# Second outer gated layer: one more chunk as a whole 32-bit product, the back half's transposes one chunk later, and the front half's roundings grouped

**Profiler page.** The page is one execution under the profiler, slowest core; times in us unless marked ns, Lnnn a source line. Parts: engine busy times, 40 slices in busy tenths (PEclk is TensorE's granted clock), DMA queues, the critical chain, the costliest instruction groups (busy, mean ns, idle before and its releaser), DMA issues.

```text
span 140.9 us, 3216 instructions; the slowest of 8 cores (139.5 to 140.9 us)
## 1 busy us (share of the span) xinstructions
PE 129.5 (92%) x918; PEld 97.2 (69%) x918; DVE 84.3 (60%) x213; ACT 88.0 (63%) x197; POOL 35.9 (26%) x64
## 2 busy tenths in 40 slices
PE   4999879999979999999999999996899979999992
PEld 1358579999945675666557565553599758999991
DVE  1618886463498899899848926125575767452011
ACT  4026898842378899688729759862552168996420
POOL 6308750000446350015105115402200134100000
PEclk9999999999999999999999999999999999999999
DMA  2976304440200000000000000000000000000002
GB/s 79 212 213 185 135 5 99 99 141 5 74 0 2 0 5 2 0 0 0 7 0 0 0 0 5 0 5 2 0 0 0 5 0 7 0 5 5 5 0 74
DMA packets 2612, 4.84 MB, mean 34 GB/s; under 512 B 672, under 2 KB 1056, under 8 KB 2592
## 3 DMA queue, kind: packets, MB, share of 16 engines
q1 hardware_dynamic: 2448, 4.56, 12.0%
q10 hardware_dynamic: 144, 0.01, 0.1%
HBM read 4.30 MB, written 0.26 MB: 32 GB/s over the span
## 4 chain that ended last, share of the span: by engine, by line
PE 80%; DVE 6%; issue 6%; ACT 4%; POOL 1%; DVEq 0%; ACTq 0%; POOLq 0%
PE psum L413 22%; PE psum L933 9%; PE psum L893 9%; PE psum L447 8%; PE psum L729 6%; PE psum L967 6%; PE psum L301 4%; PE psum L310 4%; PE psum L895 3%; PE psum L856 3%; ACT place L334 1%; PE psum L250 1%; PE psum L1006 1%; PE psum L1055 1%; PE psum L326 1%
## 5 line engine op out<-in xcount | busy, mean ns | idle before, releaser
L413 PE MATMUL psum<-wide,h 128*128 128x256 f32 x256 | 32.0, 285 | 1.5 <-DVE place L357 1.3
L413 PEld LDWEIGHTS psum<-wide,h 128*128 128x128 f32 x256 | 31.0, 191 | 2.3 <-issue 2.3
L902 DVE TENSOR_REDUCE neg_max<-psum 128x1 f32<-128x384 f32 (+3 forms) x44 | 25.7, 637 | 3.7 <-PE psum L895 3.2
L944 ACT ACTIVATE place<-psum 128x512 f32<-128x512 f32 x40 | 22.3, 601 | 8.3 <-PE psum L933 7.8
L893 PE MATMUL psum<-wide,qT 128*128 128x512 f32 (+1 forms) x44 | 18.4, 427 | 0.4
L933 PE MATMUL psum<-qT,wide 128*128 128x384 f32 (+2 forms) x64 | 17.5, 355 | 0.5 <-ACT place L944 0.2
L955 POOL TENSOR_SCALAR_AFFINE_SELECT place<-place 128x512 f32<-128x512 f32 x16 | 10.1, 647 | 30.3 <-ACT place L944 30.3
L729 PE MATMUL psum<-zero 128*128 128x512 bf16 x42 | 13.9, 464 | 1.9 <-DVE ones L1210 1.9
L183 POOL TENSOR_TENSOR ln_factor<-ln_base,exponent 128x2 f32<-128x2 f32 x8 | 5.5, 694 | 30.9 <-DVE ln_base L163 30.6
L437 ACT ACTIVATE hy<-psum,scales 128x256 f32<-128x256 f32 x16 | 7.6, 476 | 9.2 <-PE psum L413 8.9
L933 PEld LDWEIGHTS psum<-qT,wide 128*128 128x128 f32 x64 | 10.3, 192 | 3.5 <-issue 3.2
(11 more groups left out here) (128 smaller groups left out, 213.4 us busy)
## 6 DMA issues: line engine op xcount, KB each, us to landing
raw_h<-in_ffn_h SPq DMA_DIRECT2D x4, 512.0 KB, 5.8
raw_w<-in_ffn_w SPq DMA_DIRECT2D x2, 256.0 KB, 4.1
place<-in_attn_w SPq DMA_DIRECT2D x2, 256.0 KB, 3.9
x<-in_x SPq DMA_DIRECT2D x1, 256.0 KB, 3.0
w<-in_ffn_w SPq DMA_DIRECT2D x1, 256.0 KB, 3.0
wa<-in_attn_qkvo SPq DMA_DIRECT2D x1, 256.0 KB, 3.1
iw<-in_attn_w SPq DMA_DIRECT2D x1, 256.0 KB, 2.6
out_x<-x SPq DMA_DIRECT2D x2, 128.0 KB, 1.7
```

Source lines behind the costliest of these rows:

```text
L413: last = pe.matmul(bank, w[:, k, cols], self.b.H[:, j, src, k, dp], start=(k == 0 and dp == HI), stop=(k == KC - 1 and dp == LO))
L902: v.tensor_reduce(neg_max[:, c % 2, i, r0:r0 + n], seen, AX_X, ALU.max, negate=True).then_inc(X.read["dve"], 1)
L944: act.activation(PT[:, c % 2, u], psum[:, score_bank(n), :], ACT.Exp, scale=SCALE).then_inc(exps, 1)
```

**Old kernel.**

| what | value |
|---|---|
| time, median of 3 runs (range) | 142.47 us (142.43 to 142.54) |
| the profiled execution's own time | 142.71 us |
| span of the profiled execution, slowest core | 140.9 us |
| spans of the 8 cores | 139.5 to 140.9 us |
| granted TensorE clock | 0.998 to 1.000 of full speed |
| PE (TensorE) busy | 129.5 us, 92% of the span |
| ACT (ScalarE) busy | 88.0 us, 63% |
| DVE (VectorE) busy | 84.3 us, 60% |
| `silu` of a chunk, L334 on ACT, mean | 468 ns |
| multiplication of a chunk, L357 on DVE, mean | 481 ns |
| PE busy from 111.00 to 115.94 us of the span | 4.34 of 4.94 us |
| PE busy from 118.60 to 140.90 us of the span | 19.45 of 22.30 us |

**Reference program.**

```python
def _L0_ffn_ref(x, w1_w, w1_s, w2_w, w2_s, h1_w, h1_s, h2_w, h2_s, w3_w, w3_s):
    def _tlin(x, w, s):
        return jnp.einsum('bsi,oi->bso', x, w) * s
    h = jax.nn.silu(_tlin(x, w1_w, w1_s)) * _tlin(x, w2_w, w2_s)
    h = jax.nn.gelu(_tlin(h, h1_w, h1_s), approximate=False)
    h = jax.nn.gelu(_tlin(h, h2_w, h2_s), approximate=False)
    return _tlin(h, w3_w, w3_s)
x = L0_attn_x
x = x + 0.5 * _L0_ffn_ref(_layernorm(x, axis=-1), L0_ffn_w1_w, ...)
x = x + _L0_attn_ref(_layernorm(x, axis=-1), L0_attn_wq, ...)
x = x + 0.5 * _L0_ffn_ref(_layernorm(x, axis=-1), L0_ffn_w1_w, ...)
```

**Change tried.** In the last network's first layer, TensorE computes chunk 1 of the front also as a whole 32-bit product (outside the branch on the flag); the transposes of the back half come after chunk 2 instead of after chunk 1, and chunk 3 of the front after them. ScalarE does the `silu` of chunks 0 to 2, the back's rounding of the transposed input, the `silu` of chunk 3, then all four roundings of the front, then the back; before, each rounding stood behind the next chunk's `silu`. VectorE multiplies chunks 0 to 2, writes the back's low part, multiplies chunk 3, writes the low parts of chunks 2 and 3 and only then multiplies the back's chunk 0. The order of the ring's banks follows the order of the chunks.

```diff
--- before.py
+++ after.py
@@ -274,12 +274,14 @@
         kw = {} if weight is None else {"scale": weight}
         act.activation(self.b.xTw[:, 0], self.ring.bank(name, SH), ACT.Copy, **kw).then_inc(self.xT_first, 1)
 
-    def pe_gated_first(self, pe, layer, weights):
+    def pe_gated_first(self, pe, layer, weights, chunks):
 
         pe.wait_ge(self.xT_first, 1)
-        for kind, w in zip("au", weights):
-            bank = self.ring.pe_take(pe, (layer, kind, 0, 0), SH)
-            pe.matmul(bank, w[:, 0:P], self.b.xTw[:, 0], start=True, stop=True).then_inc(self.ring.filled, 1)
+        for c in chunks:
+            for kind, w in zip("au", weights):
+                bank = self.ring.pe_take(pe, (layer, kind, 0, c), SH)
+                pe.matmul(bank, w[:, c * P:(c + 1) * P], self.b.xTw[:, 0], start=True,
+                          stop=True).then_inc(self.ring.filled, 1)
 
     def act_xT_whole(self, act, j):
         name = ("xT", "a", j)
@@ -500,7 +502,7 @@
     uses += gated_uses("ia", 1, range(IY_AFTER), ring) + [(("iy", 0), "dve", 7)]
     uses += gated_uses("ia", 1, range(IY_AFTER, KC), ring) + [(("iy", 1), "dve", 1), (("xT", "a", 0), "dve", 0)]
     ring = cycle([2, 3, 4, 5, 6, 1, 0])
-    uses += gated_uses("a", 0, range(2), ring) + [(("xT", "a", 1), "dve", 7)] + gated_uses("a", 0, range(2, KC), ring)
+    uses += gated_uses("a", 0, range(3), ring) + [(("xT", "a", 1), "dve", 7)] + gated_uses("a", 0, range(3, KC), ring)
     uses += gated_uses("a", 1, range(KC), ring)
     for layer in ("h1", "h2"):
         for j in range(HALVES):
@@ -1194,8 +1196,19 @@
                             f2.act_xT(act, "ia", 1, norms[:, 1:2])
                 f2.act_xT_first(act, "a", None)
                 f2.act_xT(act, "a", 0, None)
-                f2.act_gated(act, scales[:, 0], {(0, 1): lambda: f2.act_xT(act, "a", 1, None),
-                                                 (1, KC - 1): lambda: act_table(act, ACT.Gelu)})
+                for c in range(3):
+                    f2.act_silu(act, 0, c, scales[:, 0])
+                f2.act_xT(act, "a", 1, None)
+                f2.act_silu(act, 0, 3, scales[:, 0])
+                for c in range(KC):
+                    f2.act_gated_hi(act, 0, c)
+                f2.act_silu(act, 1, 0, scales[:, 0])
+                for c in range(1, KC):
+                    f2.act_silu(act, 1, c, scales[:, 0])
+                    if c == KC - 1:
+                        act_table(act, ACT.Gelu)
+                    f2.act_gated_hi(act, 1, c - 1)
+                f2.act_gated_hi(act, 1, KC - 1)
                 for j in range(HALVES):
                     for c in range(KC):
                         f2.act_h1(act, j, c, scales[:, 2])
@@ -1303,14 +1316,13 @@
                 ln[3].dve_moments(dve, 1, xh[1])
                 f2.dve_xT(dve, "a", 0, None)
                 ln[3].dve_normalise(dve, 1, fb.xn[:, 1], xh[1], True).then_inc(f2.xn_ready.sem, 1)
-                f2.dve_gated(dve, 0, 0, scales[:, 1])
-                f2.dve_gated(dve, 0, 1, scales[:, 1])
+                for c in range(3):
+                    f2.dve_gated(dve, 0, c, scales[:, 1])
                 f2.dve_xT(dve, "a", 1, None)
-                for j, c in ((0, 2), (0, 3), (1, 0)):
-                    f2.dve_gated(dve, j, c, scales[:, 1])
-                f2.dve_gated_lo(dve, 0, 2)
-                f2.dve_gated_lo(dve, 0, 3)
-                for c in (1, 2, 3):
+                f2.dve_gated(dve, 0, 3, scales[:, 1])
+                for c in (2, 3):
+                    f2.dve_gated_lo(dve, 0, c)
+                for c in range(KC):
                     f2.dve_gated(dve, 1, c, scales[:, 1])
                 for c in (2, 3):
                     f2.dve_gated_lo(dve, 1, c)
@@ -1441,10 +1453,10 @@
                 f2.pe_xT(pe, "a", 0, ident[:, :])
                 C.wait_read(pe, ("iy", 0))
                 pe_keep_clock(pe, "xT a")
-                f2.pe_gated_first(pe, "a", W12)
-                f2.pe_gated_by_flag(pe, "a", 0, (w1, w2), (raw_w1, raw_w2), inexact_w, [1])
+                f2.pe_gated_first(pe, "a", W12, range(2))
+                f2.pe_gated_by_flag(pe, "a", 0, (w1, w2), (raw_w1, raw_w2), inexact_w, [2])
                 f2.pe_xT(pe, "a", 1, ident[:, :])
-                f2.pe_gated_by_flag(pe, "a", 0, (w1, w2), (raw_w1, raw_w2), inexact_w, range(2, KC))
+                f2.pe_gated_by_flag(pe, "a", 0, (w1, w2), (raw_w1, raw_w2), inexact_w, [3])
                 f2.pe_gated_by_flag(pe, "a", 1, (w1, w2), (raw_w1, raw_w2), inexact_w)
                 for layer, before, w, came, src, inexact_h in (("h1", "a", h1, raw_h1, 0, inexact_h1),
                                                                 ("h2", "h1", h2, raw_h2, 1, inexact_h2)):
```

**Forecast.** TensorE was taken to bound the kernel from 118.71 us on. Some 0.2 us of wait goes, `h1` starts about 0.2 us later, part comes back: sum 0 to 0.2 us more, 142.55 us, 8 in 10 between 142.15 and 142.95.

**After the run.** New time over old: 1.0025, so close to no change.

| | before | after |
|---|---|---|
| time, median of 12 runs | 142.44 us (141.96 to 142.58) | 142.78 us (142.55 to 142.89) |
| ratio to before, 95% interval | | 1.0025 (1.0017 to 1.0032) |
| span of the slowest core | 140.9 us | 141.0 us |
| granted TensorE clock of the cores | 0.998 to 1.000 | 0.998 to 1.000 |

The changed kernel is slower by 0.34 us. Both profiles show their own slowest core, so absolute times are not compared; I count from the start of the front's transposes in this layer (before 110.76 us, after 110.63 us), which the change doesn't touch.

A forecast was written before the change was run, and what follows sets the result against it.

The forecast's parts named there:

- my three chances: Whole kernel's time: faster by over 0.2% 0.20, within 0.2% 0.52, slower by over 0.2% 0.28.
- TensorE bounds the kernel from `h1` on: From 118.71 us TensorE runs `h1`, `h2` and last layer nearly without a gap; only moving their start counts.
- The wait for the front's low part goes: Ahead of the front's `h1`: chunk 3's low part ends at about 117.8 instead of 118.64, removing some 0.2 us.
- The back half starts about 0.35 us later: Back's transposes, now behind chunk 2, move from 114.22 to about 114.6; its first product from 116.15 to 116.5 us.
- `h1` starts 0.2 us later: Front's `h1` starts when the back ends, at 118.9 instead of 118.71 us, a loss of about 0.2 us.
- the strongest way to a slower kernel: Back's first multiplication frees `h1`'s bank late and pushes ScalarE's back and table load out, 0.5 us in all: 142.97 us.
- Part of it comes back: Back's `h1` waits about 0.25 us for its own low parts, so it still starts near 122.9 us.

**Why the prediction was half right.**

I had forecast 142.55 us, at most 0.2 us more than before, because a later start of the back would push `h1` back by 0.2 us and most of that would be absorbed. The time was 142.78 us, 0.34 us more than before. It lies in the range I had given, 142.15 to 142.95 us, but that is luck as far as the path goes: the back did not start later, and `h1` was late for another reason and by three times as much. Of my three chances the change fell into slower by over 0.2% (0.25%, interval 0.17 to 0.32%), to which I had given 0.28, and not into the likeliest.

**The main cause.** The change has VectorE write the front's last two low parts before it multiplies the back's chunk 0. That multiplication is what frees the PSUM bank into which `h1`'s first product goes. Its input was there at 117.20 us, it began at 117.88 us, and `h1` began at 119.20 us, 0.62 us later than before, counted from the front's transposes. With that product in a free bank and nothing else altered, `h1` began 0.52 us earlier and the time was 142.49 us; with the multiplication put back ahead of the low parts, 142.40 us. Both are the time of the kernel before, 142.43 us, within 0.1 us.

**Why the bank came so late.** By the lengths of the kernel before, the new order alone would not have made it late. The two low parts took 1.33 us, against 0.75 us in the kernel before: the second subtraction took 0.96 us instead of 0.42 us, beside a subtraction on GpSimd, which took 0.92 us instead of 0.74 us. With its usual length, I estimate, the multiplication would have ended 0.54 us earlier, 7.19 us after the transposes, where it ended before (7.21 us). So the loss is explained by the order together with this one long subtraction, for which the grouped roundings bring the work of two engines side by side. The traces agree in this: of the six kernels only the changed one and the one with the free bank have the two overlap in this layer, and on all 16 of their cores that subtraction took 0.95 to 0.96 us; in the other four kernels it took 0.41 to 0.42 us on all 32 cores. No run moves GpSimd's work alone, so that the overlap is the cause is not tested by itself.

**TensorE bounds the kernel from `h1` on: right.** From `h1` on its products run nearly without a gap, so only their start counts.

**The wait for the front's low part goes: the low part came earlier, but it had held nothing.** The last low part of the front came 0.55 us earlier (7.33 against 7.88 us after the transposes; I had estimated it at about 117.8 us, it was 117.96, and by the usual length of the subtraction it would have been about 117.4). I had read from the chain of waits that `h1` starts behind it. But there TensorE had entered the branch in front of `h1` at 118.44 us, before that low part ended at 118.64 us, and the code asks for that low part only behind the branch. What it did ask for ahead of the branch was the low part of chunk 2 (7.54 us after the transposes) and the bank (7.21 us). With another bank `h1` began at the same place, 7.94 us; the low part of chunk 2 and TensorE's own way through its list end there at nearly the same time, and no run parts them. With low parts early and the bank free, `h1` still began at 8.05 us. So there was no 0.2 us to be won here.

**The back half starts about 0.35 us later: wrong.** This step failed. I had charged each whole chunk 1.10 us, and with chunk 2 in front of them I moved the back's transposes from 114.2 to 114.6 us. Two whole chunks took 1.97 us together, so the second adds 0.87 us. And TensorE had been idle ahead of chunk 1 (113.00 to 113.40 us), while the transposes wait for VectorE's normalised input: they begin 0.15 us behind it in both kernels. The back's first product began 5.41 us after the front's transposes, against 5.39. The kernel before with the whole product alone took 142.43 us.

**`h1` starts 0.2 us later: wrong in size and cause.** It was 0.62 us. I had named what happened, the bank freed late, as the strongest way to a slower kernel and put 0.5 us on it, for which ScalarE's list and its table load had to slip too. The table load slipped by only 0.12 us (9.29 against 9.17 us after the transposes). ScalarE's order did not cost by itself: with its block of four roundings kept, the loss was gone. With the lengths of the kernel before, the two low parts and the multiplication end at about the old time, so that sum would not have given the loss; what it lacked is that two subtractions at once take longer. The first network of the kernel before shows such a pair:
```profile
19.33 0.74 POOL L380 TENSOR_TENSOR wide<-place,wide 128x256 fp32r<-128x256 f32 x1 [1.46 <-ACT wide L340]
19.60 0.76 DVE L380 TENSOR_TENSOR wide<-place,wide 128x256 fp32r<-128x256 f32 x1 [0.45 <-ACT wide L340]
```

From the bank's release to the first product 0.84 us pass in the changed kernel. In them TensorE's list goes through the wait for the bank, those for three low parts, about 0.11 us apart, and the branch on the flag, which took 0.32 us (TensorE's queue, operation, count, shortest/median/longest in ns, first and last start):
```profile
L402 PEldq COMPARE_BRANCH  x1: 318/318/318, 118.8 to 118.8; - x1
```
The Trainium skill, page "Advanced Engine Details and Errata", section Control Flow Timing, puts a compare-and-branch at about 108 ns. The trace doesn't agree, with 210 ns for this branch in the kernel before and 318 ns after, and the measurement decides.

**Part of it comes back: right, a little more than expected.** I had read 0.25 us of waiting after the first 32 products of `h1` and said that a later start would eat it up. The 128 products took 15.78 us from their start to the last layer's start before and 15.45 us after, so 0.33 us came back, and 0.62 - 0.33 = 0.29 us stayed on that core. With the bank freed, the gap after 32 products was there again. What ends it is the back's own low parts, which ScalarE's table load holds up and which came at nearly the same time in all kernels (the last at 11.81 to 11.96 us after the transposes), and a branch behind the first of those that TensorE asks for. The Trainium skill, page "ScalarE: Activation LUTs", section What ACT_TABLE_LOAD costs, gives 1283 ns for the load, and the trace agrees, 1.28 us; it adds about 1380 ns of drain to each switch, and here the next instruction of ScalarE starts 1.29 us after the load does, so the measurement decides for 1.3 us in all.

**What to carry to other kernels.**

When work is reordered to finish one input earlier, write down everything that the next stage's first instruction waits for, the bank or buffer it writes to as well as what it reads, and compute when each ends in the new order; here the last low part came 0.55 us earlier and the bank 0.52 us later, and the later one counts. An operation whose only visible product is wanted late can still be urgent because it frees a buffer. Then look at what the new order puts side by side on VectorE and GpSimd: lengths read from the old order need not hold (0.42 us became 0.96 us here). And ask of a wait that the chain names whether the list really asks for it at that place: a branch that starts before the named work ends shows that it doesn't. A later start in front of a gap costs only what is longer than the gap: 0.62 us at the start of `h1` were 0.29 us at the end, and going back, 0.52 us won gave 0.29.

**What the runs showed of the hardware that was not expected.**

Two whole 32-bit chunks took 1.97 us and one 1.10 us, so in a row a further chunk of 256 columns and two products costs about 0.87 us, and not the 1.10 us that a single one shows.

A subtraction of VectorE (two inputs in SBUF, 128x256) took 0.41 to 0.43 us wherever GpSimd was not subtracting at the same time, and 0.45 to 0.96 us wherever it was for more than 0.02 us. In three such pairs VectorE's ended 0.28 to 0.29 us behind GpSimd's: 117.08 behind 116.80 us and 117.96 behind 117.68 us in the changed kernel, 20.36 behind 20.07 us in the kernel before. VectorE's multiplication, which reads one input from PSUM, took 0.47 to 0.49 us beside GpSimd's subtractions as well as without them.

The same branch on the flag did not always take the same time, and it accounts for two small differences. The one in front of the front's `h1` took 210 ns in the kernel before and in that kernel with `h1`'s first product in another bank, and 318 ns in the four kernels in which chunk 1 stands outside its branch; the one in front of the back's `h1` took 410 ns in the first two and 207 ns in the other four, each on all eight cores. So the kernels with a branch less start `h1` about 0.1 us later, and then restart sooner: from the end of the back's low part of chunk 2 to the third product behind the gap 0.95 us pass in the first two, and 0.82 to 0.86 us in the three others that have the gap. From that product to the last layer all six take 11.27 or 11.28 us. This accounts for the two kernels in which the multiplication came at its old time and chunk 1 stood outside its branch, which reached the last layer 0.06 to 0.08 us sooner than the kernel before, although `h1` began 0.15 us later. Why it takes 0.2, 0.3 or 0.4 us is open; no run tests it.
